# Strassen's seven products in every matmul stage of a gated linear-attention layer on eight cores

**Profile.** One profiled execution on the slowest core, in us unless ns is written; L12 is line 12 of the kernel. 1 busy time (PEld: TensorE's weight loads), 2 busy tenths in 40 slices (PEclk: granted clock), 3 DMA queues, 4 the chain that ended last, 5 costly groups with the idle time before them and its releaser, 6 DMA issues. The chain is left out here.

```text
span 3964.2 us, 45283 instructions; the slowest of 8 cores (3936.9 to 3964.2 us)
## 1 busy us (share of the span) xinstructions
PE 3708.4 (94%) x17414; PEld 1696.2 (43%) x17414; DVE 987.8 (25%) x2054; ACT 707.8 (18%) x1211; POOL 240.8 (6%) x454
## 2 busy tenths in 40 slices
PE   2799999959989999999999999999995999999998
PEld 2344444424434444444444444444442444444443
DVE  6487888851210101010101010101010000010000
ACT  2222223210012222222222222222221000000000
POOL 0000000000000000000000000000000111111110
PEclk9999999979999999999999999999998999999999
DMA  5322332227334434435444444443445867667553
GB/s 173 54 59 54 62 67 59 54 76 195 75 69 93 99 75 101 91 76 106 85 82 100 85 87 94 86 96 84 93 99 156 272 227 247 229 230 257 202 205 120
DMA packets 217682, 473.02 MB, mean 119 GB/s; under 512 B 45104, under 2 KB 151808, under 8 KB 207104
## 3 DMA queue, kind: packets, MB, share of 16 engines
q0 software_dynamic: 50208, 176.19, 23.4%
q1 hardware_dynamic: 164960, 285.53, 21.9%
q10 hardware_dynamic: 2304, 8.39, 0.5%
HBM read 495.24 MB, written 109.05 MB: 152 GB/s over the span
## 5 line engine op out<-in xcount | busy, mean ns | idle before, releaser
L582 PE MATMUL ps_up<-xnT,wupT 128*128 128x512 bf16 x4096 | 927.8, 380 | 14.5 <-DMA wgT<-wg 14.5
L717 PE MATMUL ps_dn<-ysl,wdt 128*128 128x512 bf16 x4096 | 889.9, 380 | 44.9 <-DMA ysl<-y 38.6
L588 PE MATMUL ps_g<-xnT,wgT 128*128 128x512 bf16 x4096 | 925.8, 379 | 0.0
L717 PEld LDWEIGHTS ps_dn<-ysl,wdt 128*128 128x128 bf16 x4096 | 401.3, 98 | 533.3 <-issue 54.4
L645 DVE SCALAR_TENSOR_TENSOR u_t<-ps_up,usc,sg_t 128x512 bf16<-128x512 f32 x256 | 192.1, 750 | 1703.3 <-ACT sg_t L623 1703.3
L582 PEld LDWEIGHTS ps_up<-xnT,wupT 128*128 128x128 bf16 x4096 | 401.2, 98 | 499.5 <-issue 17.7
L588 PEld LDWEIGHTS ps_g<-xnT,wgT 128*128 128x128 bf16 x4096 | 400.8, 98 | 483.3
L623 ACT ACTIVATE sg_t<-ps_g,gsc 128x512 f32<-128x512 f32 x256 | 175.9, 687 | 1449.4 <-PE ps_g L588 1449.4
L499 PE MATMUL ps_s<-ctxr,wot 128*128 128x512 bf16 x1024 | 225.7, 384 | 53.0 <-DMA ctxr<-ctx 53.0
L343 PE MATMUL ps_q<-xnT,wT 128*128 128x512 bf16 x1024 | 232.8, 381 | 41.9 <-DVE tq_t L395 24.4
L741 DVE TENSOR_TENSOR ot<-gt,sl 128x512 f32<-128x512 f32 x64 | 44.3, 692 | 842.7 <-ACT gt L729 842.7
(11 more groups left out here) (70 smaller groups left out, 1464.1 us busy)
## 6 DMA issues: line engine op xcount, KB each, us to landing
wdt<-wd SPq DMA_DIRECT2D x64, 2048.0 KB, 10.2
wupT<-wup POOLq DMA_DIRECT2D x64, 512.0 KB, 6.1
wgT<-wg POOLq DMA_DIRECT2D x64, 512.0 KB, 8.9
wdr<-wd POOLq DMA_DIRECT2D x64, 512.0 KB, 11.4
y<-ystage SPq DMA_DIRECT2D x64, 512.0 KB, 5.2
wd<-wst SPq DMA_DIRECT2D x32, 1024.0 KB, 8.7
ysl<-y SPq DMA_DIRECT2D x32, 1024.0 KB, 14.2
wT<-wqkv POOLq DMA_DIRECT2D x48, 512.0 KB, 9.6
```

What stands on the lines that cost most here:

```text
L582: ins = e.matmul(ps_up[c % 2][:], wupT[j % 2][:, d * 128:(d + 1) * 128], z3[:, d, c * TC:(c + 1) * TC], start=(d == 0), stop=(d == NDT - 1))
L588: ins = e.matmul(ps_g[c % 2][:], wgT[j % 2][:, d * 128:(d + 1) * 128], z3[:, d, c * TC:(c + 1) * TC], start=(d == 0), stop=(d == NDT - 1))
L717: ins = e.matmul(ps_dn[idx % 4][:], wdt[idx % 3][:, a2 * 128:(a2 + 1) * 128], ysl3[c % 2][:, a2, :], start=(a2 == 0), stop=(a2 == 63))
```

**Timings so far.**

| what | value |
|---|---|
| median of 3 runs | 3962.34 us (3962.01 to 4476.89) |
| the profiled execution's own time | 3965.74 us |
| its span, slowest core (all cores) | 3964.2 us (3936.9 to 3964.2) |
| PE (TensorE matmul) busy | 3708.4 us, 94%, 17,414 matmuls |
| VectorE (DVE) busy | 987.8 us, 25% |
| ScalarE (ACT) busy | 707.8 us, 18% |
| GpSimd (POOL) busy | 240.8 us, 6%, nearly all of it issuing DMAs |
| DMA | 473 MB, 119 GB/s on average |
| granted TensorE clock, mean of each core | 0.986 to 0.988 |

**Computes.**

```python
xn = layernorm(x)                                  # x: (8, 2048, 2048)
q = xn @ Wq.T + bq; k = xn @ Wk.T + bk; v = xn @ Wv.T + bv
phi_q = elu(q) + 1; phi_k = elu(k) + 1
s = (phi_q * cumsum(phi_k * v, axis=1) * SCALE) @ Wo.T + bo
h = fwht(xn * SU_ug) / 64                          # Hadamard transform over 2048
up = h @ W_up.T * (Wscale_ug[:8192] * 64)          # 2048 -> 8192
gate = h @ W_gate.T * (Wscale_ug[8192:] * 64)
y = fwht(silu(gate) * up * SU_dp) / 64             # Hadamard transform over 8192
g = silu(y @ W_down.T * (Wscale_dp * 64))          # 8192 -> 2048
out = x + s * g
```

**Change tried.** All products go over to Strassen's scheme. A job is two output tiles (256 rows) against 2048 inner elements; with two halves of 1024 tokens it makes two quads, and each quad is a 2x2x2 block product done as seven products of eight 128x128x512 matmuls. There are 128 jobs, 256 quads, in the order q/k/v (24 jobs), gate and up (64), output (8), down (32, in four parts of the inner dimension whose partial results go through DRAM).

- Operand side (activations): seven blocks (four plain ones partly overwritten, and sums) stay resident in SBUF (`bset`); at each of six changes of operand they are loaded anew block by block and VectorE builds the sums (`build`).
- Weight side: per job GpSimd makes ten sums of f32 weights into bf16 (`wsum`, 128x512 each) and ScalarE four casts (`wcast`).
- Result side: per quad ScalarE copies one bank and VectorE makes six combinations (`s_w`, `s_v`, `s_q`, `s_r`, `s_c11`, `s_c22`); later products accumulate on banks that are already being read, so TensorE waits for that copy (`s_m3`) and for `s_w` and `s_v` inside the quad. Then come the epilogues of four result tiles: for k and q, Relu and Exp on ScalarE and one VectorE operation (q one more for the context); for v, one and a scan of 512 tokens each; gate a Silu, up one VectorE operation, output one ScalarE operation. In down, parts after the first add two tiles on VectorE and two on GpSimd (`accumulate`).
- Hadamard transforms become single matmuls between the seven products ("side products"): `z1` and `z2` on the input (high and low bf16 halves through DRAM), `h1` on silu(gate)*up, `s2` on the down weights.
- All stages lie in one program block: no engine waits for a whole stage to end.

The core of the diff:

```diff
...
+STEPS = [(0, 3, 0, True), (1, 4, 1, True), (2, 2, 2, True), (3, 1, 0, False),
+         (4, 0, 1, False), (5, 6, 2, False), (6, 5, 3, True)]
+
+WSUMS = [(2, 0, 3, False), (3, 0, 1, False), (4, 2, 3, False), (5, 1, 3, True), (6, 2, 0, True)]
+
...
+def side_plan():
+    plan = {}
+    for i in range(64):
+        plan[(2 + i // 2, (1, 4)[i % 2])] = ("z1", i)
+        plan[(14 + i // 2, (2, 5)[i % 2])] = ("z2", i)
+    h = 0
+    for n in range(2 * J_UG, 2 * J_WO):
+        if kind(n) == "u":
+            for s in (0, 1, 3, 4):
+                plan[(n + 1, s)] = ("h1", h)
+                h += 1
+    for j in range(J_D, NJ):
+        for i in range(4):
+            plan[(2 * (j - 2) + 1, i)] = ("s2", 8 * (j - J_D) + i)
+            plan[(2 * (j - 1), i)] = ("s2", 8 * (j - J_D) + 4 + i)
+    return plan
+
+
...
+        bset = sb("bset", [128, 7 * 8192], BF16)
+        b5d = bset[:].rearrange("p (b h k t) -> p b h k t", b=7, h=2, k=8)
+        wring = [sb(f"wring{i}", [128, 7 * 1024], BF16) for i in range(2)]
+        raw = [sb(f"raw{i}", [128, 2048], F32) for i in range(2)]
...
+        def bank(n, role):
+            return ps[(4 * n + role) % 6]
...
+            def wsum(j, u, t):
+                w, a, b, sub = WSUMS[t]
+                if t == 0:
+                    if j < J_D:
+                        e.wait_ge(s_raw[u].h, 16 * (j + 1))
+                    else:
+                        e.wait_ge(s_s2e.h, 8 * (j - J_D) + 4 * u + 4)
+                    if j >= 2:
+                        e.wait_ge(s_mm.h, 14 * (j - 1))
+                ins = e.tensor_tensor(wring[j % 2][:, w * 1024 + u * 512:w * 1024 + (u + 1) * 512],
+                                      raw[u][:, a * 512:(a + 1) * 512], raw[u][:, b * 512:(b + 1) * 512],
+                                      op=ALU.subtract if sub else ALU.add)
+                if t == 4:
+                    s_ws.inc(ins)
...
+            def accumulate(n, p):
+                i = 0 if p == 11 else 3
+                src = qb[n % 2] if p == 11 else vr[n % 2]
+                e.wait_ge((s_c11 if p == 11 else s_c22).h, n + 1)
+                e.wait_ge(s_pl[n % 2].h, 16 * PREV_LOADS[n])
+                dst = prev[n % 2][:, i * 512:(i + 1) * 512]
+                s_pa.inc(e.tensor_tensor(dst, dst, src, op=ALU.add))
...
+            for n in range(NQ):
+                j, h = divmod(n, 2)
+                for s, (w, b, role, first) in enumerate(STEPS):
+                    if s == 0:
+                        e.wait_ge(s_ws.h, 2 * (j + 1))
+                        e.wait_ge(s_wc.h, 4 * (j + 1))
+                        if n < 2:
+                            e.wait_ge(s_b0.h, 4 * (n + 1))
+                            e.wait_ge(s_b0e.h, n + 1)
+                        elif n in STAGE_OF_QUAD or n - 1 in STAGE_OF_QUAD:
+                            e.wait_ge(s_bb.h, 20 * (STAGE_OF_QUAD[n - h] - 1) + 10 * (h + 1))
+                        if n >= 2:
+                            e.wait_ge(s_c11.h, n - 1)
+                    elif s == 1 and n >= 2:
+                        e.wait_ge(s_c22.h, n - 1)
+                    elif s == 2 and n >= 1:
+                        e.wait_ge(s_q.h, n)
+                        wait_done(e, 12, n - 1)
+                    elif s == 3:
+                        e.wait_ge(s_m3.h, n + 1)
+                    elif s == 4:
+                        e.wait_ge(s_w.h, n + 1)
+                    elif s == 5:
+                        e.wait_ge(s_v.h, n + 1)
+                    elif s == 6 and n >= 1:
+                        e.wait_ge(s_r.h, n)
+                        wait_done(e, 21, n - 1)
+                    for k in range(8):
+                        ins = e.matmul(bank(n, role)[:], wring[j % 2][:, w * 1024 + k * 128:w * 1024 + (k + 1) * 128],
+                                       b5d[:, b, h, k, :], start=(first and k == 0), stop=(k == 7),
+                                       skip_group_check=not first)
+                    s_mm.inc(ins)
+                    side(n, s)
...
+            for n in range(NQ):
+                j, h = divmod(n, 2)
+                if n >= 1:
+                    epilogue(n - 1, 11)
+                e.wait_ge(s_mm.h, 7 * n + 1)
+                if n >= 2:
+                    e.wait_ge(s_q.h, n - 1)
+                elif n == 0:
+                    e.wait_ge(s_xn.h, 16)
+                s_m3.inc(e.copy(mw[n % 2], bank(n, 0)[:]))
+                evacuate(n, 0)
+                if n >= 1:
+                    epilogue(n - 1, 22)
+                    if kind(n - 1) == "d" and part(n - 1) == 3:
+                        final(n - 1)
+                evacuate(n, 1)
+                if h == 0 and j + 1 < NJ:
+                    wcast(j + 1, 0)
+                evacuate(n, 2)
+                evacuate(n, 3)
+                if h == 0 and j + 1 < NJ:
+                    wcast(j + 1, 1)
+                epilogue(n, 12)
+                evacuate(n, 4)
+                epilogue(n, 21)
+                evacuate(n, 5)
+                evacuate(n, 6)
...
+            def build(n, k):
+
+                if n + 1 in STAGE_OF_QUAD:
+                    f, h = STAGE_OF_QUAD[n + 1], 0
+                elif n in STAGE_OF_QUAD:
+                    f, h = STAGE_OF_QUAD[n], 1
+                else:
+                    return
+
+                def two(b, a0, a1, op):
+                    for q in range(2):
+                        ks = slice(4 * q, 4 * q + 4)
+                        s_bb.inc(e.tensor_tensor(b5d[:, b, h, ks].rearrange("p k t -> p (k t)"),
+                                                 b5d[:, a0, h, ks].rearrange("p k t -> p (k t)"),
+                                                 b5d[:, a1, h, ks].rearrange("p k t -> p (k t)"), op=op))
+
+                if k == 0:
+                    e.wait_ge(s_bl[(1, h)].h, 16 * f)
+                    e.wait_ge(s_bl[(0, h)].h, 16 * f)
+                    two(2, 0, 1, ALU.add)
+                elif k == 1:
+                    e.wait_ge(s_bl[(6, h)].h, 16 * f)
+                    two(4, 6, 0, ALU.subtract)
+                    e.wait_ge(s_bb.h, s_bb.n)
+                    two(6, 6, 1, ALU.add)
+                else:
+                    e.wait_ge(s_bl[(5, h)].h, 16 * f)
+                    two(3, 5, 1, ALU.subtract)
+                    e.wait_ge(s_bb.h, s_bb.n)
+                    two(5, 5, 0, ALU.add)
+
...
+            for n in range(NQ):
+                d0 = kind(n) == "d" and part(n) == 0
+                e.wait_ge(s_mm.h, 7 * n + 2)
+                e.wait_ge(s_m3.h, n + 1)
+                s_w.inc(e.tensor_tensor(mw[n % 2], bank(n, 1)[:], mw[n % 2], op=ALU.add))
+                if n >= 1:
+                    epilogue(n - 1, 11)
+                e.wait_ge(s_mm.h, 7 * n + 3)
+                e.wait_ge(s_w.h, n + 1)
+                if n >= 2:
+                    wait_done(e, 22, n - 2)
+                    if n - 2 in PACC:
+                        e.wait_ge(s_pa.h, 2 * PACC[n - 2] + 2)
+                s_v.inc(e.tensor_tensor(vr[n % 2], bank(n, 2)[:], mw[n % 2], op=ALU.add))
+                if n >= 1:
+                    epilogue(n - 1, 22)
+                    if kind(n - 1) == "d" and part(n - 1) == 3:
+                        final(n - 1)
+                z_low(n, 1)
+                build(n, 0)
+                e.wait_ge(s_mm.h, 7 * n + 4)
+                if n >= 2:
+                    wait_done(e, 11, n - 2)
+                s_q.inc(e.tensor_tensor(qb[n % 2], mw[n % 2], bank(n, 0)[:], op=ALU.subtract))
+                e.wait_ge(s_mm.h, 7 * n + 5)
+                e.wait_ge(s_v.h, n + 1)
+                s_r.inc(e.tensor_tensor(vr[n % 2], vr[n % 2], bank(n, 1)[:], op=ALU.subtract))
+                epilogue(n, 12)
+                build(n, 1)
+                e.wait_ge(s_mm.h, 7 * n + 6)
+                e.wait_ge(s_q.h, n + 1)
+                if d0 and n - 2 >= 2 * J_D:
+                    e.wait_ge(s_pst[n % 2].h, 16 * PREV_STORES[n - 2])
+                s_c11.inc(e.tensor_tensor(prev[n % 2][:, 0:512] if d0 else qb[n % 2], bank(n, 2)[:], qb[n % 2],
+                                          op=ALU.add))
+                epilogue(n, 21)
+                z_low(n, 4)
+                e.wait_ge(s_mm.h, 7 * n + 7)
+                e.wait_ge(s_r.h, n + 1)
+                s_c22.inc(e.tensor_tensor(prev[n % 2][:, 1536:2048] if d0 else vr[n % 2], bank(n, 3)[:], vr[n % 2],
+                                          op=ALU.add))
+                build(n, 2)
...
```

More of the change, by code:

```diff
@@ L23, with kind, part @@
 BF = ml_dtypes.bfloat16
+STEPS = [(0, 3, 0, True), (1, 4, 1, True), (2, 2, 2, True), (3, 1, 0, False),
+         (4, 0, 1, False), (5, 6, 2, False), (6, 5, 3, True)]
+WSUMS = [(2, 0, 3, False), (3, 0, 1, False), (4, 2, 3, False), (5, 1, 3, True), (6, 2, 0, True)]
+FIRST = [0, 24, 88, 96, 104, 112, 120, 128]
+NJ = 128
+NQ = 2 * NJ
+J_UG, J_WO, J_D = 24, 88, 96
+STAGE_OF_QUAD = {2 * FIRST[f]: f for f in range(1, 7)}
+def kind(n):
+    j = n // 2
+    if j < J_UG:
```

(178 more changed lines are left out.)

1202 lines of the change are left out of this document (532 added, 670 removed).

**After the run.** New time over old: 1.0174, so slower.

The changed kernel takes 4032.56 us (median of 3, 4029.53 to 4534.61), against 3962.34 us: a ratio of 1.0174, 95% interval 1.0130 to 1.0218. It is slower, by about 1.7%, and some 530 us above the forecast.

What follows compares the result with a forecast made beforehand. The prediction took TensorE to bound the kernel: 3,244 us of matmuls + 110 start + 60 operand changes + 70 q, k, v stalls + 15 end = 3,499, about 3,500 us, range 3,390 to 3,690.

Steps and rivals of the forecast that it cites:

- The matmuls: Whole kernel: 15,040 full-size matmuls remain, down from 17,414 before, at 0.2157 us each, 3,244 us, all on the path.
- What the change adds goes to engines with room: Per quad of 12 to 13 us: VectorE's combinations take 4.3 us, an epilogue 3 more; they fit, hardly in q, k, v.
- The end, 15 us: End of the kernel: 15 us added to the sum.
- The start, 110 us: Before the steady matmuls: 110 us kept for the normalization and transposes ahead of them.
- The 12 half changes of operand, 5 us each: Six operand block changes, two builds each, whose last part TensorE waits for: 12 at an estimated 5 us, 60 us.
- q, k, v, 70 us of stalls: q, k, v stage: VectorE's v quad about 13.5 us, ScalarE about 10 us for q and k; 70 us of stalls.
- The rival, a GpSimd sum of 3 us as the bound: GpSimd's sums in jobs and down: at 3 us each they bound the kernel at about 4,330 us; slower given 0.06.

Runs made afterwards that it cites:

- run 19: Not a follow-up run: "run" is a verb here; VectorE's operations with two inputs in SBUF had run 19 to 37% longer beside GpSimd.

**Why the prediction was wrong.**

I forecast 3,500 us and measured 4,033. **The main cause:** the matmuls did get fewer by as much as forecast, but the gain was given back outside the steady stretch. TensorE stood waiting, or ran at the lower clock after waiting, for work that the change laid on engines that are idle half of the time or more but work in a fixed order. Above the 3,244 us of matmuls I had put 255 us; the slowest core spent some 780. The most of it are waits of 203 us in the start, 185 at the changes of operand, 120 for ScalarE's copies in the last part and 90 for the transform's products in q, k, v, and 99 us of matmuls at the lower clock. With these costs cut together (normalization back on VectorE, operand and weight sums cut to a few columns, no residual of the first Hadamard transform, the finishing's inputs loaded once and finished later) the kernel took 3,553 us: they are worth 479 us, of which 14 are the 64 matmuls that this leaves out. That kernel shows what the work costs and is no way to the layer, for its sums and loads are stale.

- **The matmuls: right.** I put 15,040 of them at 0.2157 us each. In the middle of gate and up 2,318 filled 500 us without a gap, 0.2157 each, and that stage fell from 1912 to 1632 us.
- **"What the change adds goes to engines with room": this step failed.** I judged room by busy time per quad. Over the whole run that holds: VectorE is 49% busy, GpSimd 49%, ScalarE 31%. But an engine works in its program's order; what counts is what stands ahead of the operation that TensorE needs next. With the end's inputs loaded once in place of 16 times, and nothing else changed, the last 16 quads went from 385 to 318 us in the median of the cores. I had no term for a load that such an order waits for.
- **The end, 15 us: the largest miss.** The last 16 quads take 411 us on the slowest core where their matmuls are 205; 33 us of the rest are the last change of operand. The finishing of each quad's output (four Silu on ScalarE, each with two VectorE operations behind it) needs two slices of 1 MB and 0.5 MB, loaded into one buffer that is free only when the quad before is finished. In one such cycle issue, 17 us to landing, 5.3 us of finishing and 8 us to the next issue made 31 us, and TensorE stood 14.55 us of them; long and short cycles alternate for most of the part, 25 us in the mean, where a quad has 13 us of matmuls. With the inputs loaded once the part took 318 us, and TensorE still waited 57 us for ScalarE's copies of side products (the transforms' matmuls between the seven), which stand behind the finishing. With the finishing only moved behind those copies on ScalarE it took 404, no gain. With both, and the other costs gone, it took 235 to 243, and that wait was gone. So there were two waits, one behind the other. That the order on ScalarE is the second one is argued from its 57 us: the two changes alone were not run together.
- **The start, 110 us: missed by 123.** The old start was already 135 us, 25 above my term. The rest is that GpSimd now normalizes the tiles, which neither my list of the change nor the sum has: 7.8 us each where VectorE takes 1.35 to 1.44, the longest link in a serial chain of 16. With that one operation back on VectorE the first product started at 139 us in place of 233, and the kernel took 3948 us, 0.9935 of the kernel before.
- **The 12 half changes of operand, 5 us each: mis-sized.** TensorE's waits there measured 185 us, 15 each, and the low clock after them comes on top. With the ten sums of each cut to 64 of 2,048 columns the kernel was 115 us faster, and 101 us of waits were left: VectorE now waited longer for the loaded blocks (56 us in place of 24), and the cut sums still took 60 of 188 us. So the sums are 84 of the 185 us at the least; how the rest divides between what is left of them, the loads and VectorE's order was not tried apart.
- **q, k, v, 70 us of stalls: the right place, the wrong size.** 178 us above the matmuls. Cutting GpSimd's weight sums gave 45 us back: VectorE's operations with two inputs in SBUF had run 19 to 37% longer beside GpSimd (a scan 1,643 against 1,272 ns). Leaving out the transform's residual (the low half of its input) as well gave another 90 us, of which 14 are matmuls. Whether the residual's VectorE work or its trips through DRAM weigh more was not tried apart; in the changed kernel TensorE waited 29 us for the one and 16 us for the load of the other.
- **The rival, a GpSimd sum of 3 us as the bound: it did not come.** A sum takes 1.35 us in the mean, and gate and up, with 31 us above its matmuls, is not bound by it. GpSimd did cost time, but through the normalization and through what it does to VectorE. The Trainium skill, "SBUF — State Buffer", section "SBUF: two separate sides", says that a VectorE operation with two SBUF inputs and a GpSimd operation that reads SBUF share one port pair, and that the second waits for the whole of the first. The trace agrees: operations with one input in PSUM kept 691 to 692 ns with and without GpSimd's sums, and where VectorE's operand sums met GpSimd's sums each took 2.1 to 2.3 us, a little under the 1.22 and 1.26 us of the two one after the other.

**What to carry to other kernels.**

In this kernel the fall in matmul count was worth its full price only where TensorE ran without a gap, so price the start, every change of operand and the end by themselves, from the row of the operation on the engine that will really do it. For work moved to an idle engine, follow that engine's instruction order, not its busy share, and ask of each wait in it how long the cycle of its buffer is (finish, issue, land, finish): above one step's time, as the 25 us here against a quad of 13, it bounds the loop, however idle the engines look. Where two waits stand behind each other, moving the inner one alone can show nothing, as it did here, so take them away together before calling either harmless.

**What the runs showed of the hardware.**

- GpSimd's one-input operation on 128x2048 took 7.2 us at the fastest (7.8 in the mean), 5 to 6 times VectorE's 1.35 to 1.44; its two-input sum on 128x512 only 1.8 times (1.25 us at the fastest, against 0.69). The Trainium skill, "GPSIMD Engine Reference", section "Engine selection", calls one-input operations roughly line-rate and two-input ones about twice as slow. The second agrees with the runs; the first does not for this operation with two per-partition scalars, and the measurement decides.
- The slowing of GpSimd and VectorE is mutual: ten GpSimd sums took 19.4 us beside VectorE's operand sums (five took 6.15 us elsewhere), and the operand sums 2.1 to 2.3 us in place of 1.2.
- The longer waits were followed by TensorE's lower clock. After a wait of 17.41 us eight matmuls took 3.57 us, 0.45 each, its 1.2 GHz level where 0.2158 is that of 2.4; after one of 14.55 us 32 took 9.14 us, after one of 3.55 us 7.07. In the whole run that made some 99 us: without them TensorE's busy time would have fallen by 432 us, and it fell by 333.
